# Zero bf16 matmuls in TensorE's waits, the last attention's keys and values made earlier, and two addition chains, in a fused four-layer transformer kernel

## The diff under test

It has five parts.

1. `keep_busy(n, bank)` issues n matmuls of zeros, 128x128 by 128x512 in bf16, into a bank that is free. It is called on TensorE's queue ahead of the norm of each feed-forward, of three attentions, after the searches, and within the feed-forwards.
2. The values of layer 3 are made in layer 0's first feed-forward: the projections and matmuls stand between the counts of the search's rounds, ScalarE copies, GpSimd masks. Index lists and expert work of layer 0 wait for them.
3. The keys of layer 3 are made by `keys3`, ahead of layer 2's attention in the queues of TensorE, VectorE and ScalarE. They need no mask: each head pair is multiplied as two halves of 64 rows.
4. Layer 1's additions alternate between two copies in DRAM, the second begun with zeros. Each addition waits for the one before it in its own copy. Both are read back in halves of x and added by VectorE.
5. Statistics are taken tile by tile, in the loop that finishes the tile.

Layer 0 to 2's values and other tiles move to other buffers to make room, and the fourth ring slot's first loads are issued later. Cut to its core:

```diff
+            def keep_busy(n, free):
+                for _ in range(n):
+                    pe.matmul(bank[free][:, :], zero_bf[:, 0:P], zero_bf[:, :], start=True, stop=True)
...
             # TensorE, search rounds
                     mm.then_inc(S("counted"), 1)
+                    if layer == 0:
+                        values3_beside(i)
...
+            def values3():
+                def proj(c):
...
+                def out(c):
+                    pe.wait_ge(S("kblk"), 4 + c + 1)
+                    if c >= 2:
+                        pe.wait_ge(S("a_sb"), 6 + c - 1)
+                    for b in range(B):
+                        mm = pe.matmul(bank[2 + c % 2][:, b * D:(b + 1) * D], kblk[:, c % 2, b * P:(b + 1) * P],
+                                       aw3_sb[:, 3, c, :], start=True, stop=True)
+                    mm.then_inc(S("kmm"), 1)
+                return proj, out
+            def values3_beside(i):
+                proj, out = values3()
+                for c in ((), (), (3, 4), (), (), (5, 6), (), (), (7,), ())[i]:
+                    proj(c)
+                if i not in (2, 5, 8):
+                    out((1, 2, None, 3, 4, None, 5, 6, None, 7)[i])
+            def keys3():
+                def proj(c):
+                    if c >= 2:
+                        pe.wait_ge(S("projT"), 11 + c - 1)
+                    pe.matmul(bank[3 + c % 2][:, 0:BK], aw3_sb[:, 1, c, :], ctx_sb[:, :], start=True, stop=True).then_inc(S("proj"), 1)
+                def out(c):
...
+                    for s in range(2):
+                        rows3 = slice(64 * s, 64 * s + 64)
+                        mm = pe.matmul(bank[((5, 6), (7, 0))[q % 2][s]][:, (c % 2) * BK:(c % 2 + 1) * BK], aw3_sb[rows3, 0, c, :],
+                                       kT3[rows3, c % 4, :], start=True, stop=True)
...
             def attention(layer):
                 if layer == 3:
-                    pe.wait_ge(S("a_sb"), 6 + 16)
+                    keep_busy(5, 3)
+                    pe.wait_ge(S("a_sb"), 14 + 8)
+                    pe.wait_ge(S("a_sb"), 6 + 8)
...
             def attention1():
+                for p in range(2):
+                    pe.wait_ge(S(f"sent{p}"), 160)
+                keep_busy(14, 7)
...
             def attention2():
                 pe.wait_ge(S("wqT"), 1)
+                keys3()
...
+                pe.wait_ge(S("x_in"), 48)
+                keep_busy(8, 7)
                 query(0)
...
             # end of search
                 ranks(taken, n, e).then_inc(S("slot_ranks"), 1)
+                keep_busy(10, 0)
...
             # ahead of each feed-forward
+                    keep_busy(5, 3)
                     normed(layer)
+                    if layer == 0:
+                        values3_first()
...
             # GpSimd, layer 1's experts
                 def scatter_add(e):
                     pool.wait_ge(S("eo"), 20 + e + 1)
-                    if e:
-                        pool.wait_ge(S("added"), 16 * e)
-                    pool.indirect_dma_start(xd, bass.IndirectOffsetOnAxis(idx[:, e:e + 1], 0), eo[:, e % 3, :], None,
-                                            compute_op=ALU.add).then_inc(S("added"), 16)
+                    if e >= 2:
+                        pool.wait_ge(S(f"sent{e % 2}"), 160 + 16 * (e // 2))
+                    pool.indirect_dma_start(xd_odd if e % 2 else xd, bass.IndirectOffsetOnAxis(idx[:, e:e + 1], 0), eo[:, e % 3, :], None,
+                                            compute_op=ALU.add).then_inc(S(f"sent{e % 2}"), 16)
...
             # VectorE
-            def stats(n):
...
+            def tile_stats(t):
+                chain(dve.bn_stats(st6[:, t, :], x[:, t, :]))
+                chain(dve.bn_aggr(mv[:, t, :], st6[:, t, :]))
...
+            def keys3():
+                for c in range(8):
+                    dve.wait_ge(S("proj"), 12 + c + 1)
+                    if c >= 4:
+                        dve.wait_ge(S("kmm"), 16 + 2 * ((c - 4) // 2) + 2)
+                    dve.tensor_copy(kT3[:, c % 4, :], bank[3 + c % 2][:, 0:BK]).then_inc(S("projT"), 1)
...
             def index_lists(layer):
+                dve.wait_ge(S("kmm"), 8 + 8)
```

More of the change, by code:

```diff
@@ L295, in load_weights @@
                 sp.dma_start(unit_view(layer, slot), fw[layer][u]).then_inc(S(f"w_in{slot}"), 16)
-            for u in range(4):
+            for u in range(3):
                 load_weights(0, u, u)
@@ L304, in _ @@
                          ).then_inc(S("padded"), 16)
+            sp.dma_start(xd_odd.rearrange("(b p) d -> p b d", p=P), rowpad[:, 0:D].unsqueeze(1).broadcast_to([P, T, D])
+                         ).then_inc(S("padded"), 16)
+            sp.wait_ge(S("attn_done"), 1)
+            load_weights(0, 3, 3)
             rowd0_t = rowd0.rearrange("(t p) c -> p t c", p=P)
@@ L338, in _ @@
                 load_weights(2, u, u)
-            sp.wait_ge(S("added"), 16 * 16)
-            sp.dma_start(x[:, :, :], xd_t).then_inc(S("x_in"), 16)
+            for p in range(2):
+                sp.wait_ge(S(f"sent{p}"), 160 + 8 * 16)
+            xd_odd_t = xd_odd.rearrange("(t p) d -> p t d", p=P)
+            for h, landed in enumerate(("x_in", "x_back")):
+                half = slice(4 * h, 4 * h + 4)
+                sp.dma_start(x[:, half, :], xd_t[:, half, :]).then_inc(S(landed), 16)
+                sp.dma_start(ysum[:, 0, half, :], xd_odd_t[:, half, :]).then_inc(S(landed), 16)
+            sp.wait_ge(S("attn_done"), 3)
+            for e in range(5, 8):
+                sp.dma_start(w3[:, e * F3_UNIT:(e + 1) * F3_UNIT], fw3[e]).then_inc(S("w3_in"), 16)
             for u in range(2, 8):
@@ L435, in blocks, with mask_values3 @@
                                 in1=m[:, :].unsqueeze(2).broadcast_to([P, 8, KEYS]), op=ALU.mult).then_inc(S("kblk"), 1)
[L436 to L447, removed]
+                            pool.wait_ge(S("kblk"), 12 + B * c + b + 1)
+            def mask_values3():
+                pool.wait_ge(S("pair_of"), 1)
+                for c in range(8):
+                    pool.wait_ge(S("projT"), c + 1)
+                    if c >= 2:
+                        pool.wait_ge(S("kmm"), 8 + c - 1)
+                    pool.tensor_tensor(
+                        out=kblk[:, c % 2, 0:512].rearrange("p (b h k) -> p b h k", b=B, h=2),
+                        in0=projT[:, c % 2, :].rearrange("p (b k) -> p b k", b=B).unsqueeze(2).broadcast_to([P, B, 2, KEYS]),
+                        in1=hm64[:, :].unsqueeze(1).unsqueeze(3).broadcast_to([P, B, 2, KEYS]),
+                        op=ALU.mult).then_inc(S("kblk"), 1)
             def rsqrt(n):
@@ L458, in clear_values @@
                 if layer:
-                    pool.wait_ge(S("attn_done"), layer)
-                    pool.memset(Vb[:, 0:1024], 0.0).then_inc(S("vclear"), 1)
+                    pool.wait_ge(S("x_down"), 32)
+                    pool.memset(wring[:, 3, 0:1024], 0.0).then_inc(S("vclear"), 1)
                     pool.wait_ge(S("vclear"), EARLIER["vclear"][layer] + 1)
                     return
-                chain(pool.memset(Vb[:, 0:B * H * (n + 1)], 0.0))
+                chain(pool.memset(wring[:, 3, 0:B * H * (n + 1)], 0.0))
                 chain(pool.memset(v[0:64, :, :, 0, n:n + 1], 1.0))
@@ L538, in _ @@
                         clear_values(layer)
-                    blocks(layer)
+                        blocks(layer)
                     rsqrt(2 * layer)
@@ L613, in prep @@
                                   fm2[:, :].rearrange("p c h s e -> p (c h s e)"), start=True, stop=True).then_inc(S("vproj"), 1)
[L614 to L636, removed]
@@ new lines, in values3 @@
+            def values3():
+                def proj(c):
+                    if c >= 2:
+                        pe.wait_ge(S("projT"), c - 1)
+                    pe.matmul(bank[c % 2][:, 0:BK], aw3_sb[:, 2, c, :], ctx_sb[:, :], start=True, stop=True).then_inc(S("proj"), 1)
+                def out(c):
+                    pe.wait_ge(S("kblk"), 4 + c + 1)
+                    if c >= 2:
+                        pe.wait_ge(S("a_sb"), 6 + c - 1)
[4 more added lines that the diff above has]
+                return proj, out
@@ new lines, in values3_first @@
+            def values3_first():
+                proj, out = values3()
+                pe.wait_ge(S("aw3_in"), 16)
+                proj(0)
+                proj(1)
+                out(0)
+                proj(2)
+            def values3_beside(i):
+                proj, out = values3()
+                for c in ((), (), (3, 4), (), (), (5, 6), (), (), (7,), ())[i]:
+                    proj(c)
+                if i not in (2, 5, 8):
+                    out((1, 2, None, 3, 4, None, 5, 6, None, 7)[i])
@@ new lines, in keys3 @@
+            def keys3():
+                def proj(c):
+                    if c >= 2:
+                        pe.wait_ge(S("projT"), 11 + c - 1)
```

(107 more changed lines are left out.)

58 lines of the change are left out of this document (34 added, 24 removed).

## The computation

```python
x = x + _L0_xattn_ref(_layernorm(x), ctx, ctx, fside, ...)   # 16 heads
x = x + _L0_ffn_ref(_layernorm(x), Wr, W1, W2)               # 8 experts, each takes its best 320 choices
x = x + _L1_xattn_ref(ctx, ctx, _layernorm(x), ...)          # exponential feature map
x = x + _L1_ffn_ref(_layernorm(x), ...)                      # 16 experts, each takes its best 128 tokens, and a shared part
x = x + _L2_xattn_ref(_layernorm(x), ctx, ctx, mask, ...)
x = x + _L2_ffn_ref(_layernorm(x), ...)                      # 16 experts, two per token, summed densely, and a shared part
x = x + _L3_xattn_ref(_layernorm(x), ctx, ctx, ...)          # 16 heads of width 64
x = x + _L3_ffn_ref(_layernorm(x), ...)                      # 8 experts, one per token

def _L3_xattn_ref(q, k, v, Wq, Wk, Wv, Wo):                  # k and v are ctx
    K = jnp.einsum('bsm,hmd->bhsd', k, Wk)
    V = jnp.einsum('bsm,hmd->bhsd', v, Wv)
    ...
```

## Baseline

| what | value |
|---|---|
| time, median of 3 runs (lowest to highest) | 717.8 us (717.79 to 731.2) |
| the profiled execution's own time | 715.11 us |
| its span in the trace | 713.4 us |
| mean granted TensorE clock | 0.814 of full |
| TensorE busy with matmuls | 472.5 us, 66% |
| VectorE busy | 300.5 us, 42% |
| ScalarE busy | 174.7 us, 24% |
| GpSimd busy | 171.8 us, 24% |

### Its profile

How to read it: one execution, slowest core, us unless ns; L and a number is a source line. 1 busy time by engine, 2 the same in 40 slices (tenths; PEclk the granted TensorE clock), 3 DMA queues, 4 the chain that set the end, 5 groups by cost and what they waited for, 6 DMA issues and landing times.

```text
span 713.4 us, 7100 instructions
## 1 busy us (share of the span) xinstructions
PE 472.5 (66%) x2438; PEld 293.8 (41%) x2440; DVE 300.5 (42%) x758; ACT 174.7 (24%) x358; POOL 171.8 (24%) x190
## 2 busy tenths in 40 slices
PE   5995422699158866635778527568997969631983
PEld 2575321456124434332445414343333636530662
DVE  4884763013434544772221123654442068530220
ACT  2552000233113111100333213221223534201331
POOL 5000002735810000002555420000003623223232
PEclk9996555779669985866999957859999999955997
DMA  7800100325300001010677210000104020004000
GB/s 258 276 1 0 33 0 16 88 78 189 122 0 1 1 1 33 1 29 17 199 210 194 57 34 1 0 1 11 33 23 157 1 94 1 0 9 164 14 18 1
DMA packets 29476, 42.17 MB, mean 59 GB/s; under 512 B 7076, under 2 KB 23597, under 8 KB 29314
## 3 DMA queue, kind: packets, MB, share of 16 engines
q1 hardware_dynamic: 24194, 35.06, 14.9%
q0 software_dynamic: 4960, 6.27, 4.3%
q10 hardware_dynamic: 288, 0.39, 0.2%
HBM read 33.31 MB, written 9.12 MB: 59 GB/s over the span
## 4 chain that ended last, share of the span: by engine, by line
PE 39%; DVE 22%; issue 16%; DMA 10%; POOL 7%; ACT 5%; POOLq 0%; SPq 0%; DVEq 0%; ACTq 0%
DMA residual<-eo,idx 5%; PE bank L981 3%; PE bank L989 3%; PE bank L746 2%; PE bank L1026 2%; DMA xgr<-rows,idx 2%; DVE ind L1952 2%; PE bank L1030 2%; PE bank L886 2%; PE bank L1022 2%; DVE PT L1732 2%; POOL rstd L451 2%; PE bank L902 2%; PE bank L1074 1%; DVE lg L1657 1%
## 5 line engine op out<-in xcount | busy, mean ns | idle before, releaser
L451 POOL TENSOR_TENSOR rstd<-ve,neghalf 128x8 f32<-128x8 f32 x8 | 13.2, 1653 | 186.7 <-DVE ve L1561 186.6
L442 POOL TENSOR_TENSOR kblk<-projT,hm 128x512 f32<-128x512 f32 x16 | 16.7, 1041 | 85.5 <-ACT projT L1239 85.4
L655 PE MATMUL bank<-A,xaT 128*128 128x512 f32 x64 | 33.0, 641 | 2.4 <-ACT xaT L1239 2.4
L515 POOL DMA_INDIRECT residual<-eo,idx x16 | 25.3, 1582 | 36.4 <-DMA residual<-eo,idx 23.4
L1239 ACT ACTIVATE PT<-bank 128x512 f32<-128x512 f32 x48 | 27.1, 595 | 28.4 <-PE bank L1182 19.0
L2038 DVE SCALAR_TENSOR_TENSOR PT<-bank,xgr,sg 128x512 f32<-128x512 f32 x16 | 12.0, 751 | 50.2 <-ACT sg L1464 50.2
L902 PE MATMUL bank<-ind,ones_bf 128*128 128x56 bf16 (+1 forms) x160 | 12.9, 240 | 29.3 <-DVE ind L1952 29.3
L486 POOL DMA_INDIRECT A<-rows,from_row x20 | 19.2, 961 | 53.1 <-DVE from_row L1886 47.3
L981 PE MATMUL bank<-pr,wbig 128*128 128x320 f32 x64 | 26.5, 504 | 8.0 <-issue 5.6
L508 POOL DMA_INDIRECT xgr<-rows,idx x16 | 15.8, 985 | 58.4 <-DVE idx L1900 53.8
L2067 DVE TENSOR_TENSOR PT<-bank,sg 128x352 f32<-128x352 f32 x15 | 7.9, 525 | 51.2 <-ACT sg L1498 51.2
(11 more groups left out here) (373 smaller groups left out, 1130.5 us busy)
## 6 DMA issues: line engine op xcount, KB each, us to landing
wbig<-in_fw SPq DMA_DIRECT2D x16, 768.0 KB
wbig<-in_fw SPq DMA_DIRECT2D x8, 544.0 KB, 5.1
wbig<-in_fw SPq DMA_DIRECT2D x8, 512.0 KB
wbig<-in_aw SPq DMA_DIRECT2D x1, 2048.0 KB, 8.9
sorted_rows<-rowpad SPq DMA_DIRECT2D x1, 1950.0 KB, 17.8
Vb<-sorted_rows SPq DMA_DIRECT2D x3, 650.0 KB, 5.5
wbig<-in_fw SPq DMA_DIRECT2D x8, 192.0 KB
choices<-rowpad SPq DMA_DIRECT2D x1, 1024.0 KB, 20.4
```

Of the source, the lines that this page charges most:

```text
L442: pool.tensor_tensor(out=kblk[:, c % 2, 0:512].rearrange("p (b h k) -> p b h k", b=B, h=2), in0=projT[:, c % 2, :].rearrange("p (b k) -> p ...
L451: pool.tensor_tensor(out=rstd[:, :], in0=ve[:, :], in1=neghalf[:, :], op=ALU.pow).then_inc(S("ln_rstd"), 1)
L515: pool.indirect_dma_start(xd, bass.IndirectOffsetOnAxis(idx[:, e:e + 1], 0), eo[:, e % 3, :], None, compute_op=ALU.add).then_inc(S("added" ...
L655: mm = pe.matmul(bank[2 * j + c][:, :], xaT[:, j, :], A[:, b, 8 * c:8 * c + 8, :].rearrange("p h k -> p (h k)"), start=True, stop=True)
```

## A guess before measuring

The prediction saw time lost to the last norm's wait behind keys and values, one addition chain, serial statistics and a low clock. Its terms, -25 - 11 + 3 - 7 - 18 + 5 = -53, gave 665 us, range 645 to 690 us.

## Measured

Change in run time: -4.7%.

| | before | after |
|---|---|---|
| time, median of 10 executions each | 717.36 us | 682.86 us (678.64 to 694.85) |
| ratio of the times | | 0.9525, 95% interval 0.9484 to 0.9565 |
| profiled execution: time, span | 715.11 us, 713.4 us | 683.28 us, 681.5 us |
| mean granted clock | 0.814 | 0.852 |

The kernel became faster by 34.5 us (4.75% by the ratio), inside the range that was given, toward its slow end. Some executions of a kernel run at a lower granted clock and take longer; the ratios leave these out, while the times are medians of all.

The account below looks back on a forecast made before the run.

Parts of the forecast that it names:

- Keys and values, -25 us: Before layer 3's norm: moving sixteen key and value steps on GpSimd removes 25 of a 25.8 us wait.
- 5 us paid in the first search: Layer 0's search: value matmuls put there can outlast TensorE's gaps at the low clock, plus 5 us.
- Two chains, -11 us: Layer 1's feed-forward: two addition chains end near 399 us at TensorE's pace, not at 409.83 us, minus 11 us.
- +3 us for the second copy: After layer 1's additions: the second residual copy must be read and added on VectorE, about 3 us more.
- Statistics tile by tile, -7 us: Ends of seven stages: a serial pass over eight tiles goes, 1 us each, partly given back inside VectorE's loops.
- The clock, -18 us: All stages: zero matmuls lift TensorE's clock, minus 18 us; up to 8 us of matmul in the third attention alone.
- The way to a slower kernel: Whole kernel: zero matmuls only delay (about +25 us), search +10, keys cost 11; near 722 us, chance of slower 0.03.

## Looking back

### Why the prediction was right, and its sum too hopeful

The time fell from 717.36 to 682.86 us; 665 us was forecast, with a range up to 690 us. **The main cause of the gain is that the last attention's keys and values left the end of layer 2's feed-forward.** There the reciprocal root of the last attention's norm had waited 25.76 us behind them, and now waits 0.15 us; the stage fell by 23.9 us, of the 34.5 us in all. With keys and values put back just ahead of the last attention, and everything else kept, the kernel took 700.43 us, by the ratios 18.8 us more. Leaving out the zero matmuls (695.89 us) cost 10.7 us by the ratios, and a single chain of additions (692.79 us) 11.5 us. Each of these figures is uncertain by 6 to 10 us, so the order of the last two is not settled, and that the three add to more than the gain does not show that they overlap.

**Keys and values, -25 us.** Right in kind and nearly in size, as the 25.76 us show. The prediction also had 5 us paid in the first search: that was right in kind, and measured 3.8 us (from the root to the index lists 41.06 us, with keys and values put back 37.25 us). What was left out is the price of the keys. VectorE copies them before it adds the two copies of x, and with keys and values put back the way from the last addition to the norm was 13.48 us in place of 16.31 us, 2.8 us less.

**Two chains, -11 us, and +3 us for the second copy.** The mechanism was right, but the first term was mis-sized: sixteen experts at TensorE's 3.85 us from 341.38 us on end at 403 us, not at the 399 us that was written, so the forecast's own numbers gave 7 us. The starts of the sixteen additions now span 58.83 us in place of 66.90 us, a gain of 8.1 us, and at 3.92 us each they stand close to TensorE's own pace. That the last addition was issued by 399.53 us, as forecast, is partly luck: the rest came from the higher clock ahead of the loop, where the way from the root to the first addition fell from 69.08 to 64.47 us. The way from the last addition to the norm grew by 6.3 us, not 3: 2.8 us for the keys, 2.0 us for statistics tile by tile (with them in one pass it was 14.31 us), and 1.5 us that remain for the second copy.

**Statistics tile by tile, -7 us.** This step, a serial pass taken off the end of seven stages, failed. After the last tile of an attention they do shorten the tail: in layer 0 from 2.8 us (66.21 us, where x is ready, to 68.98 us) to 1.0 us (68.06 to 69.02 us), in all four attentions by 6.1 us. But as a chain, in which each operation waits for the one before, a tile costs 0.55 us in place of 0.29 us. Where several tiles come at once, the tail grows: at the end of layer 2's feed-forward from 3.9 to 5.9 us, and with the kernel's start and the ends of the two feed-forwards before it by 6.5 us together. By the traces the sum is near nothing. With the statistics in one pass again the kernel took 690.47 us (680.60 to 693.36), which does not settle its sign.

**The clock, -18 us.** The least certain term was mis-sized (leaving out the zero matmuls cost 10.7 us) and, above all, misplaced. The prediction named the first search, where they brought nothing (41.06 us with them, 41.09 us without), and layer 2's attention, with up to 8 us. That attention stayed at 0.72 of the full clock, before and after. In layer 1's attention the zero matmuls ended 12 us before the first useful one: TensorE sat idle for 12.09 us, its matmuls then ran at the lower level, 1.2 GHz (granted clock 0.50), and the first block of scores took 6.29 us, where the kernel before, without zero matmuls, took 5.92 us. When 56 zero matmuls stood there in place of 14, the idle time was 0.30 us, the block took 3.90 us, and the stage fell from 73.08 to 67.91 us. What the zero matmuls did bring lies in layer 1's feed-forward: 0.92 of the clock against 0.82, and 139.61 us against 149.39 us, when they were all left out. The Trainium skill, "TensorE: Matmul & The Clock Gate", section "HAM oscillation — how this bites in real kernels", says that a long enough wait between two bursts of matmuls throttles the clock again, so that each burst starts slow. The trace agrees, with the 2.07 us against 1.13 us of the same four matmuls after 12.09 and 0.30 us of idle time.

**The way to a slower kernel** did not come about. It had the zero matmuls delay each stage by 3 us and raise nothing, the search grow by 10 us, and the keys give back 11 us. Leaving the zero matmuls out made the kernel slower and not faster, the search grew by 2.7 us, and the keys gave back 2.8 us.

### What to carry to other kernels

Work that depends on nothing computed late, such as projections of a constant context, belongs in the waits of an earlier stage; count what it costs there, also on engines that only copy for it. Where zero matmuls are to hold the clock, look at the idle time between them and the useful ones: here 14 that ended 12.09 us early brought that stage's start nothing, and 56 that ended 0.30 us early did. Per-tile bookkeeping pays where tiles are finished one by one, and costs where they come all at once and each step waits for the last.

### What the runs showed of the hardware that was not expected

Layer 2's attention, with nearly the same useful work in all, took 44.34 to 51.95 us in the profiled executions of the kernels before and after and of four variants (keys and values put back, no zero matmuls, one chain of additions, more zero matmuls), and the length goes roughly with the granted clock: 0.79 in the shortest, 0.67 to 0.72 in the four between, 0.61 in the longest, where TensorE's matmuls took 35.73 us in place of 29.05 us in the kernel after. So the clock can move a stage by 6 us while its work stays the same, and a difference of that size in the total is read stage by stage before it is put down to an edit. The longest is the one with a single chain of additions, but the variant with statistics in one pass, whose two chains stood, had this stage at 0.61 and 51.98 us too; with one trace of each, whether an edit elsewhere or only the execution moved it is not shown, and why the clock fell stays open.
